# Relative-bias products of an attention layer: 8 block-diagonal 128x128 weights per PSUM bank in place of 32 of 32x32

## The chip, the cores and the metric

The kernel runs on one core of one Trainium2 chip. The metric is the device time of one execution in microseconds, from the first to the last instruction and what lies around them. Before the change three runs took 854.05, 857.74 and 858.89 us; the median, 857.74 us, is what the changed kernel is held against.

## The reference, cut to what matters

Two transformer layers on x of 16 sequences x 256 tokens x 128 features. Layer 0 is a linear scan and a mixture of 8 experts, layer 1 an attention with 16 heads of 8 features and again a mixture of 8 experts. Only the scores of the attention are touched:

```
scores = einsum('bhqd,bhkd->bhqk', q, k)
rel_idx = clip(pos[None, :] - pos[:, None], -32, 32) + 32
rel = rel_emb[rel_idx]
scores = scores + einsum('bhqd,qkd->bhqk', q, rel)
scores = where(causal, scores, -1e18)
attn = softmax(scores)
```

The second einsum is the relative bias. Behind a distance of 32 the bias of a query is one number for all keys, so the kernel computes it apart only for keys within two blocks of 32 positions of the query, and folds the rest into the keys.

## The kernel before, in words

The whole program is written out by hand for five engines with semaphores; each engine's list is executed in the order in which it is written. TensorE's clock, the stages and their places on the time axis: layer 0 to about 256 us (its experts from 73 us on), the projections of the attention to 308 us, the attention to about 590 us, the experts of layer 1 to the end.

**Projections.** `queries_keys_values(c)` (L1954) makes queries, keys and values for eight chunks c of 512 tokens (two sequences). VectorE (`rotated`, L1412), GpSimd (L775) and ScalarE (`high_parts`, L964) rotate them and split each into two bf16 parts, in buffers QR, KR, HI, LO and VT (L220 to L224), and SyncE stores them to DRAM (L549, L551) under the semaphores s_qst. The queries of a pair of sequences come back as QG (L538): four row groups of 32 partitions, each with eight of the pair's 32 heads (16 of each sequence).

**Attention.** Eight pairs of sequences, i = 0 to 7 (`pair`, L2178), each in two rounds of 24 score banks, in six parts of four. `scores` (L1998) makes a bank with products of 32 rows (L2013, L2018), each row group into a bank of its own, and `add_bias` (L2027) adds the bias to it by products with an identity (L2036). In round 1 VectorE takes maxima of the banks (`maxima`, L1457); they go by DMA into the rows of the queries (`move_maxima`, L573). In round 2 the products are made again, and ScalarE exponentiates each bank (`exponentials`, L1011). The score banks are a ring of five.

**The bias.** `relative_scores(i, k, g)` (L1969) makes the bias of pair i in eight banks g = 0 to 7, in PSUM banks 5 and 6 in turn. A bank holds, for the 128 partitions (4 row groups x 32 keys), 512 columns: the 8 heads of the row group x 8 blocks of 32 queries x 8 queries x. For g of 4 and more one block falls away, and 7 blocks are left. For each x and each of the four row groups a there is one product, with a weight of 32x32 that is a window into the table GTB (96 columns long, the same table in each row group):

```
out = bank[5 + g % 2][:, :].rearrange("p (g b x) -> p g b x", g=PH, x=8)[:, :, 0:BLK - kind, :]
queries = QG[k][:, :, :].rearrange("p g (b q) -> p g b q", q=REL)[:, :, kind:BLK, :]
ins = mm(out[rows, :, :, x], GTB[rows, first:first + 32], queries[rows, :, :, q], ...)
```

So 32 products a bank, whose 64 (or 56) columns are read from QG 64 bytes apart and written to the bank 32 bytes apart. VectorE takes each bank out in two bf16 parts (`bias_out`, L1447 and L1449), and a bank of this pair waits until the one two before it is out. The banks of pair 0 are made during the projections, two behind each chunk c from 4 on (L2209 to L2218); those of pair i + 1 between the parts of round 2 of pair i: g 0 ahead of part 0, g 1 behind it, g 2 behind part 1, g 3 behind part 2, g 4 behind part 3, g 5 and g 6 behind part 4, g 7 behind part 5. The weighted values (L2068, L2072) and the weighted relative embeddings (L2097) of pair i - 1 stand between the parts of round 1 of pair i; part 1 of round 2 carries an output projection (`project`, L2108).

**Tables and buffers.** All large buffers are ranges of one SBUF array (`arena`), placed by hand. GTB is written by VectorE in layer 0 (L1404, semaphore s_tb). The projection buffers lay behind everything that the attention keeps (`attn_end`); PT, the array of the exponentials, lies below it.

Of the kernel before, what the change touches and what calls it, by code (L numbers as in the profile page):

```python
# [17 lines left out]
BF16 = mybir.dt.bfloat16  # L18
# [5 lines left out]
P = 128  # L24
B, S, D = 16, 256, 128
TOK = B * S
NT = TOK // P
CH = 512
NC = TOK // CH
TPC = CH // P  # L30
N = 16
H, HD = 16, 8
REL = 32
# [11 lines left out]
BLK = S // REL  # L45
BX = 2 * REL - 1
BQ = 2 * REL
BG = 8
PQ = S + P
PX = PQ + REL  # L50
# [31 lines left out]
def build(nc, A, out):  # L82
    ctx = ExitStack()
    with ctx:
# [3 lines left out]
        def sem(name):  # L88
            return ctx.enter_context(nc.semaphore(name))
# [94 lines left out]
        R = Region(dense_base)  # L184
        RT_1 = R.take(2 * CH).rearrange("p (s n) -> p s n", s=2)
        RT_2 = R.take(2 * CH).rearrange("p (s n) -> p s n", s=2)
        assert R.at <= scan_end

        before_attention = max(scan_end, moe0_end)
# [27 lines left out]
        ropes = R.take(4 * S).rearrange("p (w t) -> p w t", w=4)  # L217
        rel0 = R.take(1)
        relv = R.take(HD)
        QR = R.take(2 * CH).rearrange("p (s n) -> p s n", s=2)  # L220
        KR = R.take(2 * CH).rearrange("p (s n) -> p s n", s=2)
        HI = R.take(2 * QS * CH, BF16).rearrange("p (s w n) -> p s w n", s=QS, w=2)
        LO = R.take(2 * QS * CH, BF16).rearrange("p (s w n) -> p s w n", s=QS, w=2)
        VT = R.take(QS * TPC * H * VW).rearrange("p (s t n) -> p s t n", s=QS, t=TPC)  # L224


        R = Region(attn_end)
# [13 lines left out]
        below = R.take(P)  # L241
        restart = R.take(NE)
        reach = R.take(E * KT).rearrange("p (e k) -> p e k", e=E)
        rows0 = R.take(NT * RW)
        W1S = R.take(W1W)
        cmp, cmpd = [arena[:, R.at + k * LIST * E:R.at + (k + 1) * LIST * E] for k in range(2)]
# [114 lines left out]
        s_cr = sem("s_cr")  # L361
        s_tab = sem("s_tab")
        s_tb = sem("s_tb")
        s_in = [sem("s_in0"), sem("s_in1")]
        s_vin = sem("s_vin")
        s_gen = sem("s_gen")
# [342 lines left out]
        def _(pool):  # L709
# [46 lines left out]
            nc.gpsimd.memset(ACC[:, :, :], 0.0).then_inc(s_zero, 1)  # L756
            pool.wait_ge(s_zero, 1)
            nc.gpsimd.memset(VT[:, :, :, :], 1.0).then_inc(s_vt, 1)
            pool.wait_ge(s_gl1, 16)


# [92 lines left out]
        def _(act):  # L854
# [166 lines left out]
            def rows_out(c):  # L1021
                act.wait_ge(s_back, c + 1)
                for k in range(2):
                    nc.scalar.copy(ROWS[k][:, c * TPC:(c + 1) * TPC, 0:D],
                                   back_bank(c)[:, :].rearrange("p (t d) -> p t d", t=TPC)).then_inc(s_rows, 1)

            exponentials(0)
            def deviations(n, lo, hi):
                act.wait_ge(s_mv, 3 * NC + hi)
# [789 lines left out]
        def _(pe):  # L1819
# [149 lines left out]
            def relative_scores(i, k, g):  # L1969

                if g == 0:
                    pe.wait_ge(s_in[k], (i + 2 - k) * 16)
                if g >= 2:
                    pe.wait_ge(s_bl, i * BG + g - 1)
                elif not isinstance(i, int) or i > 1:
                    pe.wait_ge(s_re, i * 4 - 5 + g)
                elif i == 1:
                    pe.wait_ge(s_bl, BG - 1 + g)
                kind = g // 4
                out = bank[5 + g % 2][:, :].rearrange("p (g b x) -> p g b x", g=PH, x=8)[:, :, 0:BLK - kind, :]  # L1980
                queries = QG[k][:, :, :].rearrange("p g (b q) -> p g b q", q=REL)[:, :, kind:BLK, :]
                for x in range(8):
                    q = g % 4 * 8 + x
                    first = BX - 32 * kind - q
                    for a in range(4):
                        rows = slice(32 * a, 32 * a + 32)
                        ins = mm(out[rows, :, :, x], GTB[rows, first:first + 32], queries[rows, :, :, q],  # L1987
                                 start=True, stop=True, skip_group_check=True)
                ins.then_inc(s_gen, 1)

            def bank_free(i, rnd, r):
# [217 lines left out]
            for c in range(NC):  # L2209
                queries_keys_values(c)  # L2210
                if c + 2 < NC:
                    third_transposes(c + 2)
                if c == 4:
                    pe.wait_ge(s_tab, 16 * 7)
                    pe.wait_ge(s_tb, 1)
                if c >= 4:
                    for g in range(2 * c - 8, 2 * c - 6):
                        relative_scores(0, 0, g)  # L2218
# [286 lines left out]
```

## Time and profile before

| | |
|---|---|
| median of 3 runs | 857.74 us (854.05 to 858.89) |
| the profiled execution, span from first to last instruction | 855.0 us |
| the profiled execution's own time, beside its span | the page gives the span alone; the median of the runs is 2.7 us above it |
| TensorE busy with products | 779.9 us, 91% of the span |
| VectorE busy | 582.9 us, 68% |
| ScalarE busy | 374.3 us, 44% |
| GpSimd busy | 261.3 us, 31% |
| mean granted clock of TensorE | 0.910 |

A product's end is modelled, and products overlap, so a busy TensorE is not TensorE at its peak. The granted clock is 1.00 or 0.50 at any moment (2.4 and 1.2 GHz); a figure between the two is a mean over a stretch. The idle time behind a row is that of the engine just before the instructions of the row, with what ended it.

### The profile page before, as it was taken

The numbers are of one execution on the slowest core, as the hardware profiler recorded it, in microseconds if no ns is written. First come the engines' busy times: TensorE is split into PE (matmuls) and PEld (weight loads), VectorE is DVE, ScalarE is ACT, GpSimd is POOL, SyncE is SP. The second block draws the span as 40 slices with busy tenths as digits, with TensorE's granted clock in tenths as the row PEclk, the third lists the DMA queues.
The fourth block names the chain that finished last, engine by engine and source line by source line (L and its number), as shares of the span: only waits on it lengthen the run. The fifth ranks groups of instructions, "written<-read, shape, count | busy, mean of one in ns | idle before, by whom it ended". The sixth has DMA issues, their size and how long they took to land.

```text
span 855.0 us, 26029 instructions
## 1 busy us (share of the span) xinstructions
PE 779.9 (91%) x10367; PEld 544.8 (64%) x10367; DVE 582.9 (68%) x1640; ACT 374.3 (44%) x731; POOL 261.3 (31%) x258
## 2 busy tenths in 40 slices
PE   5689899999989988999999999988899789999996
PEld 4477556666655545556565566554566679899986
DVE  8487786666687996868788799887554823333315
ACT  3674121222237414364463654746665334445430
POOL 2590000000086530001211112113677524544540
PEclk9797999999998975869887799788999989999999
DMA  7710131427502973233413334322231448888838
GB/s 213 275 51 1 43 133 49 145 71 244 165 1 67 290 216 98 67 62 93 115 30 108 71 88 112 62 46 67 59 99 54 149 125 252 241 237 256 241 111 271
DMA packets 106752, 108.48 MB, mean 127 GB/s; under 512 B 48540, under 2 KB 92524, under 8 KB 105692
## 3 DMA queue, kind: packets, MB, share of 16 engines
q1 hardware_dynamic: 102332, 98.18, 39.5%
q0 software_dynamic: 4320, 8.89, 3.0%
q8 instruction: 73, 1.20, 0.6%
q14 instruction: 27, 0.22, 0.1%
HBM read 82.51 MB, written 44.45 MB: 148 GB/s over the span
## 4 chain that ended last, share of the span: by engine, by line
PE 61%; DVE 16%; DMA 6%; ACT 5%; issue 5%; POOL 4%; SPq 2%; POOLq 0%; DVEq 0%; ACTq 0%
PE bank L2328 7%; PE bank L2338 7%; DVE sb_arena L1457 6%; PE bank L1919 6%; PE bank L1930 6%; PE bank L1931 5%; PE bank L2068 4%; PE bank L1987 4%; PE bank L2013 3%; PE bank L2036 3%; ACT sb_arena L1011 2%; PE bank L2072 2%; PE bank L2248 2%; PE bank L2018 2%; PE bank L2258 2%
## 5 line engine op out<-in xcount | busy, mean ns | idle before, releaser
L1457 DVE TRANSPOSE_TENSOR_REDUCE sb_arena<-bank 128x16 f32<-128x512 f32 x192 | 120.3, 684 | 20.1 <-PE bank L2036 19.0
L1011 ACT ACTIVATE sb_arena<-bank 128x512 f32<-128x512 f32 x192 | 102.0, 628 | 47.8 <-PE bank L2036 47.8
L1102 ACT ACTIVATE sb_arena<-bank,sb_arena 128x256 f32<-128x256 f32 (+1 forms) x160 | 62.2, 448 | 84.7 <-PE bank L2328 84.1
L937 ACT ACTIVATE sb_arena<-bank 128x512 f32<-128x512 f32 x64 | 38.2, 597 | 138.0 <-PE bank L1931 138.0
L842 POOL DMA_INDIRECT expert_results<-sb_arena x71 | 68.1, 960 | 83.9 <-DVE sb_arena L1777 59.7
L1919 PEld LDWEIGHTS bank<-sb_arena 128*128 128x128 f32 x512 | 66.8, 193 | 40.1 <-issue 27.4
L1919 PE MATMUL bank<-sb_arena 128*128 128x128 f32 x512 | 69.5, 279 | 9.0 <-DVE sb_arena L1283 9.0
L1283 DVE TENSOR_TENSOR sb_arena<-sb_arena,bank 128x512 f32<-128x512 f32 x64 | 43.7, 684 | 45.3 <-ACT sb_arena L937 45.2
L2328 PE MATMUL bank<-sb_arena 128*128 128x256 f32 (+1 forms) x320 | 71.0, 366 | 2.5 <-DMA sb_arena<-in_w 1.4
L1347 DVE SCALAR_TENSOR_TENSOR sb_arena<-bank,sb_arena 128x128 f32<-128x128 f32 x256 | 71.6, 343 | 2.0 <-PE bank L1919 1.9
L834 POOL DMA_INDIRECT dispatched_rows<-sb_arena x64 | 63.7, 996 | 22.5 <-issue 17.7
L2338 PE MATMUL bank<-sb_arena 128*128 128x128 f32 x568 | 69.8, 275 | 0.0
L1930 PE MATMUL bank<-sb_arena 128*128 128x512 f32 x128 | 67.4, 609 | 0.0
L2338 PEld LDWEIGHTS bank<-sb_arena 128*128 128x128 f32 x568 | 66.6, 192 | 0.7
L1931 PE MATMUL bank<-sb_arena 128*128 128x512 f32 x128 | 65.9, 597 | 0.0
L2013 PE MATMUL bank<-sb_arena 32*128 32x256 bf16 x512 | 58.5, 307 | 7.2 <-DMA sb_arena<-sb_arena 3.1
L1987 PE MATMUL bank<-sb_arena 32*32 32x56 bf16 (+1 forms) x2048 | 63.9, 275 | 1.1 <-DMA sb_arena<-k_parts 1.0
L768 POOL TENSOR_TENSOR sb_TMP<-sb_arena,sb_GATE 128x256 f32<-128x256 f32 x16 | 11.3, 730 | 173.7 <-DVE sb_arena L1347 173.7
L2328 PEld LDWEIGHTS bank<-sb_arena 128*128 128x128 f32 x320 | 54.5, 194 | 9.2 <-DVE sb_arena L1767 1.7
L1447 DVE CAST sb_arena<-bank 128x512 bf16<-128x512 f32 x64 | 43.6, 681 | 21.4 <-PE bank L1987 20.7
L1987 PEld LDWEIGHTS bank<-sb_arena 32*32 32x32 bf16 x2048 | 52.0, 108 | 7.7 <-issue 3.5
L2068 PE MATMUL bank<-sb_arena 128*9 128x256 f32 x512 | 49.2, 457 | 0.3 <-issue 0.3
(286 smaller groups left out, 1333.4 us busy)
## 6 DMA issues: line engine op xcount, KB each, us to landing
sb_arena<-in_w SPq DMA_DIRECT2D x40, 578.0 KB, 5.1
dispatched_rows<-in_padding SPq DMA_DIRECT2D x8, 2064.0 KB, 9.8
sb_arena<-q_parts SPq DMA_DIRECT2D x8, 512.0 KB, 5.9
sb_arena<-k_parts SPq DMA_DIRECT2D x8, 512.0 KB, 7.1
context_rel<-sb_arena SPq DMA_DIRECT2D x256, 8.0 KB
sb_arena<-expert_results SPq DMA_DIRECT2D x16, 256.0 KB, 6.1
sb_arena<-dispatched_rows SPq DMA_DIRECT2D x31, 129.0 KB, 2.3
q_parts<-sb_arena SPq DMA_DIRECT2D x24, 128.0 KB, 3.1
```

The lines of the kernel that those rows point to most:

```text
L842: nc.gpsimd.indirect_dma_start(yD[:, :], bass.IndirectOffsetOnAxis(ap=rid[:, k, r:r + 1], axis=0), YS[:, k, r, :], None).then_inc(s_yo[k], 16)
L1011: nc.scalar.activation(dst, src, ACT.Exp).then_inc(s_ex, 1)
L1347: ins = v.scalar_tensor_tensor(out=ACC[:, T, :], in0=src[:, t * D:(t + 1) * D], scalar=wstep[:, (j // NC) % 2, T:T + 1], in1=ACC[:, T, :], ...
L1457: v.tensor_reduce(dst.rearrange("p h b -> p (h b)"), ring(i, 1, r)[:, :].rearrange("p (b c) -> p b c", c=32), AX, ALU.max, apply_transpose ...
L1919: ins = mm(bank[4 + j % 4][:, t * D:(t + 1) * D], HM0[:, j % 2, t * P:(t + 1) * P], W0[:, k, 2 * F0:3 * F0], start=True, stop=True)
L1930: mm(bank[j % 2][:, :], W0[:, k, 0:F0], chunk(hT, c), start=True, stop=True)
L1931: mm(bank[2 + j % 2][:, :], W0[:, k, F0:2 * F0], chunk(hT, c), start=True, stop=True).then_inc(s_up[0], 1)
L1987: ins = mm(out[rows, :, :, x], GTB[rows, first:first + 32], queries[rows, :, :, q], start=True, stop=True, skip_group_check=True)
L2013: mm(dst[:, x * S:(x + 1) * S], KG[k][rows, g, 0:P], QG[k][rows, g, :], start=(x == 0), stop=False, skip_group_check=True)
L2068: mm(bank[5 + w % 2][32 * j:32 * j + VW, g * S:(g + 1) * S], VS[:, 2 * s, h, :], PT[:, 2 * h + s, 0:S // UN, :], start=True, stop=False, s ...
L2328: ins = mm(bank[2 * (k % 2) + b // 2][:, b % 2 * GT:b % 2 * GT + n * P], W1[:, k, b * P:(b + 1) * P], XT[:, k % 2, 0:n * P], start=True, s ...
L2338: ins = mm(bank[6 + k % 2][:, r * D:(r + 1) * D], HMT[:, k % 2, b, r * P:(r + 1) * P], W1[:, k, I1 + b * D:I1 + (b + 1) * D], start=(b == ...
```

## The change

Each bank of the bias takes 8 products in place of 32: a weight of 128x128 holds the 32x32 window four times, on its diagonal, and zeros elsewhere. 64 such weights, one for each position of the window, are built once by GpSimd in a new array `windows` of 128 x 64 x 128 bf16: one fill with zeros, and, when GTB is there (s_tb), four copies, one for each row group, that read overlapping windows of GTB. TensorE waits for the copies (s_win) where it waited for s_tb. The array needs 16 KB in each partition; it takes the place of `rows0`, which is used from the last pair on, and where the projection buffers lay before. QR, KR, HI, LO and VT move below, into the range that PT takes later; so ScalarE, before the first exponential, now waits until all stores from them are done (s_qst).

```diff
+SL = BX + REL + 1
...
         RT_2 = R.take(2 * CH).rearrange("p (s n) -> p s n", s=2)
+        RT_end = R.at
...
+        projections_end = R.at
+        R = Region(RT_end)
+        VT = R.take(QS * TPC * H * VW).rearrange("p (s t n) -> p s t n", s=QS, t=TPC)
         QR = R.take(2 * CH).rearrange("p (s n) -> p s n", s=2)
         KR = R.take(2 * CH).rearrange("p (s n) -> p s n", s=2)
         HI = R.take(2 * QS * CH, BF16).rearrange("p (s w n) -> p s w n", s=QS, w=2)
         LO = R.take(2 * QS * CH, BF16).rearrange("p (s w n) -> p s w n", s=QS, w=2)
-        VT = R.take(QS * TPC * H * VW).rearrange("p (s t n) -> p s t n", s=QS, t=TPC)
+        assert R.at <= early
...
+        assert R.at >= projections_end
+        windows = arena[:, R.at:R.at + BQ * P // 2].bitcast(BF16).rearrange("p (m x) -> p m x", x=P)
+        assert BQ * P // 2 <= NT * RW
         rows0 = R.take(NT * RW)
...
             nc.gpsimd.memset(VT[:, :, :, :], 1.0).then_inc(s_vt, 1)
+            nc.gpsimd.memset(windows[:, :, :], 0.0).then_inc(s_win0, 1)
+            pool.wait_ge(s_win0, 1)
+            pool.wait_ge(s_tb, 1)
+            for a in range(4):
+                rows = GTB[REL * a:REL * a + REL, 0:REL]
+                sliding = bass.AP(rows.tensor, rows.offset, [list(rows.ap[0]), [1, BQ], [1, REL]])
+                nc.gpsimd.tensor_copy(windows[REL * a:REL * a + REL, :, REL * a:REL * a + REL], sliding
+                                      ).then_inc(s_win, 1)
+                pool.wait_ge(s_win, a + 1)
             pool.wait_ge(s_gl1, 16)
...
+            for k in range(QS):
+                act.wait_ge(s_qst[k], 16 * QD * len(range(k, NC, QS)))
             exponentials(0)
...
                     first = BX - 32 * kind - q
-                    for a in range(4):
-                        rows = slice(32 * a, 32 * a + 32)
-                        ins = mm(out[rows, :, :, x], GTB[rows, first:first + 32], queries[rows, :, :, q],
-                                 start=True, stop=True, skip_group_check=True)
+                    ins = mm(out[:, :, :, x], windows[:, first, :], queries[:, :, :, q],
+                             start=True, stop=True, skip_group_check=True)
...
                     pe.wait_ge(s_tab, 16 * 7)
-                    pe.wait_ge(s_tb, 1)
+                    pe.wait_ge(s_win, 4)
```

TensorE's list in round 2 of pair 1, before: L1987 is the bias of the next pair, L2013 the scores, L2036 their bias, L2047 a transpose of the maxima, L2108 the output projection.

```order
L1987 MATMUL bank<-sb_arena 32x64 x32
L2013 MATMUL bank<-sb_arena 128x256 x8
L2036 MATMUL bank<-sb_arena,sb_identb 32x2x64 x32
L2047 MATMUL bank<-sb_ident,sb_arena 128x128
L1987 MATMUL bank<-sb_arena 32x64 x32
```

The same place in the changed program (19 lines further down in the file):

```order
L2006 MATMUL bank<-sb_arena 128x64 x8
L2032 MATMUL bank<-sb_arena 128x256 x8
L2055 MATMUL bank<-sb_arena,sb_identb 32x2x64 x32
L2066 MATMUL bank<-sb_ident,sb_arena 128x128
L2006 MATMUL bank<-sb_arena 128x64 x8
```

Nothing changes its place on TensorE; a bank of the bias has a quarter of the products, of four times the rows each. The second place is GpSimd's list in layer 0: L756 and L758 fill the accumulator and VT, L768 and L772 are the residual behind the experts. Before:

```order
L747 TENSOR_TENSOR sb_X<-sb_X,sb_TMP 128x512 x2
L756 MEMSET sb_arena 128x4096
L758 MEMSET sb_arena 128x1728
L768 TENSOR_TENSOR sb_TMP<-sb_arena,sb_GATE 128x256 x2
L772 TENSOR_TENSOR sb_X<-sb_X,sb_TMP 128x512
```

And changed:

```order
L757 TENSOR_TENSOR sb_X<-sb_X,sb_TMP 128x512 x2
L766 MEMSET sb_arena 128x4096
L768 MEMSET sb_arena 128x1728
L769 MEMSET sb_arena 128x8192
L775 COPY sb_arena<-sb_arena 32x64x32 x4
L787 TENSOR_TENSOR sb_TMP<-sb_arena,sb_GATE 128x256 x2
L791 TENSOR_TENSOR sb_X<-sb_X,sb_TMP 128x512
```

One fill and four copies now stand ahead of the residual that follows the experts of layer 0.

## Rows read from the trace of the kernel before

**Rows 1.** The page, part 1: busy time, share of the span, instructions.
```profile
PE 779.9 (91%) x10367; PEld 544.8 (64%) x10367; DVE 582.9 (68%) x1640; ACT 374.3 (44%) x731; POOL 261.3 (31%) x258
```
**Rows 2.** The page, part 5: the bias products, and VectorE's first reading of them.
```profile
L1987 PE MATMUL bank<-sb_arena 32*32 32x56 bf16 (+1 forms) x2048 | 63.9, 275 | 1.1 <-DMA sb_arena<-k_parts 1.0
...
L1447 DVE CAST sb_arena<-bank 128x512 bf16<-128x512 f32 x64 | 43.6, 681 | 21.4 <-PE bank L1987 20.7
```
**Rows 3.** The chain of waits, 270 to 600 us: start us, us, what.
```profile
286.92 1.93 PE bank L1987 x64
...
293.80 1.00 PE bank L1987 x32
...
443.00 1.61 PE bank L1987 x64
```
**Rows 4.** Timeline, ScalarE in round 2 of pair 3: start, us, in brackets idle before.
```profile
435.42 2.13 ACT L1011 ACTIVATE sb_arena<-bank 128x512 f32<-128x512 f32 x4 [0.22 <-PE bank L2036]
...
438.25 2.08 ACT L1011 ACTIVATE sb_arena<-bank 128x512 f32<-128x512 f32 x4 [0.70 <-PE bank L2036]
...
445.93 2.09 ACT L1011 ACTIVATE sb_arena<-bank 128x512 f32<-128x512 f32 x4 [0.76 <-PE bank L2036]
```
**Rows 5.** Timeline, ScalarE in round 2 of pair 0.
```profile
340.94 2.18 ACT L1011 ACTIVATE sb_arena<-bank 128x512 f32<-128x512 f32 x4 [0.56 <-PE bank L2036]
343.88 2.10 ACT L1011 ACTIVATE sb_arena<-bank 128x512 f32<-128x512 f32 x4 [0.77 <-PE bank L2036]
```
**Rows 6.** Windows of 10 ns, L1987 alone: PE (in flight), PEld, clock, DMA.
```profile
433.77:433.78 0.01, 0.01 (x9) 0.01 (x4) 1.00 0.00 0
...
433.88:433.89 0.01, 0.01 (x9) 0.01 (x4) 1.00 0.00 0
...
330.69:330.70 0.01, 0.01 (x9) 0.01 (x4) 0.50 0.00 0
...
330.80:330.81 0.01, 0.01 (x9) 0.01 (x4) 0.50 0.00 0
```
**Rows 7.** Line L2018, all: duration ns min/median/max, first and last start.
```profile
L2018 PEld LDWEIGHTS bank<-sb_arena x512: 90/93/147, 313.5 to 586.8; 32*128 32x128 bf16 x171
L2018 PE MATMUL bank<-sb_arena x512: 214/224/310, 313.5 to 586.8; 32*128 32x128 bf16 x171
```
**Rows 8.** Timeline, TensorE in round 2 of pair 3.
```profile
437.44 0.26 PEld L2018 LDWEIGHTS bank<-sb_arena 32*128 32x128 bf16 x16 [0.21 <-issue]
437.44 0.43 PE L2018 MATMUL bank<-sb_arena 32*128 32x128 bf16 x16
```
**Rows 9.** GpSimd by line: busy us, mean ns, idle before.
```profile
L768 POOL TENSOR_TENSOR sb_TMP<-sb_arena,sb_GATE 128x256 f32<-128x256 f32 x16 | 11.3, 730 | 173.7 <-DVE sb_arena L1347 173.7
...
L793 POOL COPY sb_arena<-sb_arena 32x1024 f32<-32x1024 f32 x8 | 8.4, 1048 | 63.4 <-ACT sb_arena L1011 63.4
...
L756 POOL MEMSET sb_arena<- 128x4096 f32 x1 | 3.5, 3509 | 0.0
```
**Rows 10.** Timeline, VectorE without and beside a fill by GpSimd.
```profile
57.06 1.10 DVE L1171 TENSOR_SCALAR sb_XN<-sb_X,sb_MV,sb_RSTD 128x128 f32<-128x128 f32 x4
...
63.38 2.24 DVE L1171 TENSOR_SCALAR sb_XN<-sb_X,sb_MV,sb_RSTD 128x128 f32<-128x128 f32 x4
```
**Rows 11.** Timeline: SyncE behind the stores, and ScalarE's first exponential.
```profile
318.16 0.36 SPq L568 DMA_DIRECT2D sb_arena<-v_rows  x1
...
330.12 2.07 ACT L1011 ACTIVATE sb_arena<-bank 128x512 f32<-128x512 f32 x4 [20.75 <-PE bank L2036]
```
**Rows 12.** Timeline, the first exponentials of round 2 of pairs 1, 5 and 6.
```profile
364.12 2.09 ACT L1011 ACTIVATE sb_arena<-bank 128x512 f32<-128x512 f32 x4 [0.83 <-PE bank L2036]
...
503.02 2.08 ACT L1011 ACTIVATE sb_arena<-bank 128x512 f32<-128x512 f32 x4 [0.83 <-PE bank L2036]
...
534.69 2.09 ACT L1011 ACTIVATE sb_arena<-bank 128x512 f32<-128x512 f32 x4 [0.83 <-PE bank L2036]
```
**Rows 13.** Windows, all engines: PE, PEld, DVE, ACT, POOL, then clock, DMA, GB/s.
```profile
444.00:446.00 2.00, 2.00 (x87) 1.45 (x78) 1.97 (x4) 1.24 (x4) 0.70 (x1) 0.62 0.15 20
```

More of the change, by code:

```diff
@@ L363, in build @@
         s_tb = sem("s_tb")
+        s_win0 = sem("s_win0")
+        s_win = sem("s_win")
         s_in = [sem("s_in0"), sem("s_in1")]
```

## The prediction

> **What bounds the kernel now.** I read the page first: TensorE is busy 91% of the span [rows 1], but that is an average over stages, so the stage of the change has to be read by itself. The page's groups give the bias products (L1987) 63.9 us in 2048 instructions, about 1.0 us for each of the 64 banks, and VectorE's first reading of the banks waited 20.7 us for them [rows 2]. Then the chain of waits from 270 to 600 us: it runs through L1987 again and again, with 1.93 and 1.00 us in the projections and 1.61 us for g 5 and g 6 of pair 3 [rows 3]. So the products are on the path at places. How much of that can be taken away is decided by who takes over, and for this I read ScalarE's timeline in round 2.
>
> Round 2 is a chain of six groups of four exponentials of some 2.1 us each. Between them ScalarE idles 0.22 us where the next scores wait only for banks that it frees itself, but 0.70 us where TensorE makes g 1, a projection and g 2 in between, and 0.76 us where it makes g 5 and g 6 [rows 4]. The other two gaps are like the first, so ScalarE is close to the bound itself: shorter bias products can shorten those two gaps and no more. At the lower clock a gap that waits for no bias is 0.56 us, and the last one 0.77 us [rows 5]. Round 1 holds no bias products and keeps its length.
>
> **What one bank costs, before and after.** Windows of 10 ns show how L1987 proceeds: the number in flight steps up by a further four at 433.77 and again at 433.88 us, so four products, one for each row group, start together, and 110 ns later the next four: eight steps, 0.88 us a bank. The same step takes 110 ns at a granted clock of 0.50 [rows 6]. So it is neither the array's clock nor the number of instructions that sets it; something at a fixed rate does, 64 columns in 110 ns. Two things are special in these products: four row groups write one PSUM bank, and their columns lie 64 bytes apart in SBUF and 32 bytes apart in the bank. The change takes the first away and keeps the second.
>
> The new product has no row in this trace. Its bounds: **110 ns** if the spacing of the columns sets the pace, as then nothing changes; and **36 ns**, from L2018, whose sixteen 128-column products run in four row groups into four banks. They take 0.43 us at full clock [rows 8], of which one product takes 0.214 [rows 7], so three steps take 0.22 us, 72 ns for 128 columns. I take 40 ns, near L2018, because there too all 128 rows of the array work and 128 partitions are written at once; a bank then takes 0.32 us, 0.56 us less. The weight of 128 columns costs nothing beside it: bf16 weights of that width load in 93 ns, beside the products before them [rows 7].
>
> The Trainium skill, "TensorEngine Tiling (Array Packing)", section "Restrictions and Gotchas", says that different row tiles cannot access one PSUM bank at the same time. By that rule the 110 ns are four turns of some 27 ns, and the sum stays as below, since ScalarE caps it. The trace bears it out as far as the factor of four goes; no run here shows it alone.
>
> **The sum.** *Attention.* In pairs 2 to 6 the gap before the third group goes from 0.70 to 0.22 us: 0.48 us. The banks g 1 and g 2 give 1.1 us, more than enough. The last gap, 0.76 us, falls to 0.56 us at the lower clock or 0.22 at the upper: 0.20 or 0.54 us. The mean clock there is 0.62 [rows 13], so it lies between. Pairs 0 and 1 run round 2 at the lower clock for the most part, and give 0.21 us each or, at the upper, as much as the others. Low end 5 x 0.68 + 2 x 0.21 = 3.8 us, high end 7 x 1.02 = 7.1; I take the middle, 5.4 us. *Projections.* The pieces of 1.93 and 1.00 us, three banks, could give 1.7 us; VectorE, reading the banks in 0.68 us steps [rows 2], takes over, so I take 1.3 us (ends 0 and 1.7).
>
> *Edits at nothing.* The fill of `windows` and its four copies: 8192 elements of two bytes against 3.5 us for 4096 of four, so 3.5 to 7.0 us, and 1.0 to 2.1 us a copy [rows 9]; together at most 15 us in GpSimd's idle 173.7 us before L768 [rows 9]. If that cover were gone, TensorE would meet it at 286.92 us, where the first bias bank starts [rows 3], 150 us after the copies. The fill can hold VectorE: four L1171 took 2.24 us beside one, 1.10 without [rows 10]. One such collision costs 1.1 us; I take none, as no L1171 follows. ScalarE's new wait: SyncE already waits for the same stores, passes at 318.16 us, and the first exponential starts at 330.12 us [rows 11], so 12 us of cover; without it each late microsecond of stores would be one. Moved buffers: the same transfers on the same queues, at other addresses.
>
> Sum against the profiled span: 855.0 - 5.4 - 1.3 = 848.3 us. The median of the runs is 2.7 us above that span, so **851.0 us**.
>
> **The rivals.** *Nothing gained.* The spacing of the columns sets the 110 ns; eight products of 110 ns take the 0.88 us that 32 took. For it: the pace does not follow the granted clock [rows 6]. Against: a factor of exactly four over L2018's pace would be chance. Time: 857.7 us. The Trainium skill, "SBUF — State Buffer", the box on cachelines in the section "Door 1: The DMA port swizzle", says that PSUM has lines of 8 bytes and that writes that are not side by side slow products down much; the mechanism is this rival's. Rows 6 agree with that as well as with the other rule, and no row tells them apart.
>
> *Slower.* Where TensorE goes from 32x32 products to another shape, its weight loads idle 0.21 us for no cause shown, as ahead of L2018 [rows 8]; from L2036 to L1987 there is no change of shape now. The 128x128 products bring one ahead of g 3, g 4, g 5 and g 7. If the pace stays at 110 ns, nothing pays for it: 4 x 0.21 x 7 = 5.9 us, 863.6 us. It decides only if the new pace is above about 85 ns, where eight steps no longer win back 0.21 us, and if ScalarE's waits do not cover it.
>
> *The clock holds.* The granted clock falls late in round 2 (0.62 as a mean over 444 to 446 us [rows 13]) and comes back in the weighted values. From the first exponential of pair 1 to that of pair 5 are 138.9 us, 34.7 a pair; from pair 5 to pair 6 it is 31.7 [rows 12], the pair with the shortest stretch at the lower clock. Products over the full array may keep the clock up: 4 x 3.0 = 12 us, and with 5 us of the gain above, 840 us. Against: they are shorter, and TensorE then waits more for ScalarE.
>
> *The change doesn't do what it says*: the order of the built program shows 8 products a bank, so this has no chance of its own.
>
> **How the numbers follow.** A measurement of this kernel can tell about 0.5% from no change: below 853.4 is faster, above 862.0 slower. Forecast 0.42, nothing gained 0.30, the clock holds 0.17, slower 0.11. The forecast's own ends are 857.7 - 7.1 - 1.7 = 849 and 857.7 - 3.8 = 854, so some fifth of it falls within 0.5%. Faster: 0.42 x 0.8 + 0.17 = 0.51; slower 0.13, with a little of nothing gained; the same 0.36. The range, 840 to 861 us, takes in the forecast, nothing gained and half of the clock's case; it leaves out that case's other half and the slower rival, 0.2 together.
>
> **What would show it.** Right: L1987's successor has 512 products, starts some 40 ns apart, and about 0.35 us a bank; ScalarE's gaps before the third and sixth group fall to 0.22 to 0.56 us; VectorE's 20.7 us for the bias shrinks to under half; the periods between first exponentials fall by about 0.7 us. Nothing gained: starts 110 ns apart, gaps as now. Slower: idle of 0.2 us ahead of g 3, g 4, g 5, g 7 and gaps above 0.8 us. The clock: no 0.50 between 440 and 560 us, periods of 32 us or less. The prediction is wrong if the gaps shrink and the periods do not, or if the first exponential waits for stores.

## The result, and the profile after

The changed kernel takes 860.56 us (median of 20 runs, 856.74 to 865.61) against 858.37 us of the kernel before in runs taken beside it: a ratio of 1.0044, 95% interval 1.0024 to 1.0064. It is slower by 0.4%, inside what I called no change and on the other side from the forecast of 851.0 us. The profiled execution has a span of 858.0 us (855.0 before) and took 859.95 us in all, so this document compares it with 855.0 in the same way as the prediction did. Three runs on record, two of the kernel before and one of an edited kernel, that lie more than about 1.5% above the fastest of their kernel are left out of all means and ratios below.

The page of the changed kernel, part 1 and two groups of part 5, which answer to [rows 1, 2]:

```profile
PE 779.6 (91%) x8831; PEld 542.7 (63%) x8831; DVE 589.8 (69%) x1640; ACT 373.8 (44%) x731; POOL 274.2 (32%) x263
...
L2006 PE MATMUL bank<-sb_arena 128*128 128x56 bf16 (+1 forms) x512 | 61.8, 282 | 2.3 <-DMA sb_arena<-k_parts 2.3
...
L1468 DVE CAST sb_arena<-bank 128x512 bf16<-128x512 f32 x64 | 43.6, 681 | 22.6 <-PE bank L2006 22.1
```

A quarter of the bias products is left, 512 for 2048, and they keep TensorE nearly as busy as before: 61.8 us for 63.9. VectorE's wait for them has not shrunk either, 22.1 us for 20.7. The timeline of TensorE in round 2 of pair 3 (start, us) and windows of 10 ns in its first group (the number in brackets behind PE's time counts products in flight) show why:

```profile
437.37 1.04 PE L2006 MATMUL bank<-sb_arena 128*128 128x64 bf16 x8
```
```profile
437.44:437.45 0.01, 0.01 (x1) 1.00 0.00 0
437.45:437.46 0.01, 0.01 (x2) 1.00 0.00 0
...
437.55:437.56 0.01, 0.01 (x2) 1.00 0.00 0
437.56:437.57 0.01, 0.01 (x3) 1.00 0.00 0
```

One product starts at 437.45 us, the next at 437.56: 110 ns, exactly the step that four small products took together [rows 6]. A bank costs what it cost. ScalarE's timeline in round 2 of pair 3, to be read beside [rows 4]:

```profile
444.10 2.09 ACT L1030 ACTIVATE sb_arena<-bank 128x512 f32<-128x512 f32 x4 [0.61 <-PE bank L2055]
...
452.10 2.10 ACT L1030 ACTIVATE sb_arena<-bank 128x512 f32<-128x512 f32 x4 [0.77 <-PE bank L2055]
```

The third group's gap fell from 0.70 to 0.61 us, the sixth's stayed where it was, 0.77 for 0.76. Forecast were 0.22 and 0.22 to 0.56. The period from one pair's first exponential to the next did fall, as forecast, from 34.1 to 33.4 us as a mean over pairs 1 to 6; but with the old 32 products and the rest of the change it is 33.5 and 33.6 us in the kernels below, so the 8 products are not what this shows.

So no gain of note, but where does the loss come from? The first exponential stands at 338.71 us, 330.12 before. Going back through the milestones, the delay is there before the attention begins, and the chain of waits of the changed kernel between 55 and 85 us (start us, us, what) names its largest piece:

```profile
63.37 1.20 DVE sb_XN L1192 x2
64.58 0.63 issue
65.20 7.03 DVE sb_XN L1192
72.23 0.04 issue
72.28 1.12 PE bank L1853 x4
```

One TENSOR_SCALAR of 128x128 takes 7.03 us. The timeline of GpSimd at that place, and all four of that line between 62 and 75 us with minimum, median and maximum in ns:

```profile
63.60 1.54 POOL L768 MEMSET sb_arena<- 128x1728 f32 x1
65.07 7.07 POOL L769 MEMSET sb_arena<- 128x8192 bf16 x1
```
```profile
L1192 DVE TENSOR_SCALAR sb_XN<-sb_X,sb_MV,sb_RSTD x4: 340/1571/7020, 63.3 to 65.2; 128x128 f32<-128x128 f32 x4
```

The instruction starts at 65.2 us, just behind the start of the new fill of `windows`, and ends at 72.23, just behind its end. The same row of the kernel before, which the prediction did not use, holds the warning:

```profile
L1171 DVE TENSOR_SCALAR sb_XN<-sb_X,sb_MV,sb_RSTD x4: 329/908/1666, 63.4 to 65.3; 128x128 f32<-128x128 f32 x4
```

The sum of 2.24 us in [rows 10] is not four instructions slowed to twice their time. One of them, 1.67 us long, stood until the 1.54 us fill that began at 63.69 us was over; the third queued behind it.

A second, smaller loss is ScalarE's own. Its timeline ahead of the first exponential:

```profile
337.41 1.28 ACT L1030 ACT_TABLE_LOAD   x1 [21.14 <-PE bank L2055]
338.71 2.07 ACT L1030 ACTIVATE sb_arena<-bank 128x512 f32<-128x512 f32 x4
```

Before, the table of the exponential was loaded at 308.09 us, during the wait. Now the load stands directly ahead of the first exponential: in the built program three of the four waits (`[waits s_qst2,s_r2,s_qst1]`, of which s_r2 is that for the scores) stand ahead of the load, so it starts only when the scores are there.

### The profile page after: what moved, and what is told of

Same layout as the page of the kernel before. It is cut to its first block, busy times and chain, and to the rows that moved or that the text cites. A ratio compares the mean times of both kernels' runs of the same rounds, so it can differ in the third digit from the quotient of the medians.

```text
span 858.0 us, 22965 instructions
## 1 busy us (share of the span) xinstructions
PE 779.6 (91%) x8831; PEld 542.7 (63%) x8831; DVE 589.8 (69%) x1640; ACT 373.8 (44%) x731; POOL 274.2 (32%) x263
## 4 chain that ended last, share of the span: by engine, by line
PE 60%; DVE 19%; DMA 5%; ACT 5%; issue 4%; POOL 3%; SPq 2%; POOLq 0%; DVEq 0%; ACTq 0%
PE bank L2347 7%; DVE sb_arena L1478 7%; PE bank L2357 7%; PE bank L1951 6%; PE bank L1940 6%; PE bank L1952 6%; PE bank L2087 4%; PE bank L2006 4%; PE bank L2032 3%; ACT sb_arena L1030 3%; PE bank L2055 3%; PE bank L2277 3%; PE bank L2091 2%; PE bank L2267 2%; PE bank L2037 2%
## 5 line engine op out<-in xcount | busy, mean ns | idle before, releaser
L2006 PE MATMUL bank<-sb_arena 128*128 128x56 bf16 (+1 forms) x512 | 61.8, 282 | 2.3 <-DMA sb_arena<-k_parts 2.3
L1468 DVE CAST sb_arena<-bank 128x512 bf16<-128x512 f32 x64 | 43.6, 681 | 22.6 <-PE bank L2006 22.1
L2006 PEld LDWEIGHTS bank<-sb_arena 128*128 128x128 bf16 x512 | 49.7, 117 | 11.0 <-issue 8.9
L1798 DVE TENSOR_TENSOR sb_arena<-bank,sb_arena 128x256 f32<-128x256 f32 (+1 forms) x40 | 15.8, 394 | 46.2 <-PE bank L2357 46.2
L2087 PE MATMUL bank<-sb_arena 128*9 128x256 f32 x512 | 47.0, 438 | 0.4 <-issue 0.4
```

The source lines that it names most:

```text
L2006: ins = mm(out[:, :, :, x], windows[:, first, :], queries[:, :, :, q], start=True, stop=True, skip_group_check=True)
L2087: mm(bank[5 + w % 2][32 * j:32 * j + VW, g * S:(g + 1) * S], VS[:, 2 * s, h, :], PT[:, 2 * h + s, 0:S // UN, :], start=True, stop=False, s ...
```

## The experiments

All kernels are edits of the changed one, and line numbers move by up to five. Four things had to be told apart: what the fill costs, what the table load costs, what the products are worth by themselves, and what sets their pace. The columns of the table: when the fill starts, the longest VectorE instruction that meets it, the first exponential (all three of the profiled execution), and the time against the kernel before. Differences in us in the text are of the means of the runs; they and the ratios differ by up to 0.2%, or 2 us, and where that matters both are told. The profile is of one execution each, and a first exponential alone scatters: it is 3.0 us apart in the changed kernel and the one with the old products, whose fills hold VectorE alike.

| kernel | fill, us | held, us | first exp, us | ratio, 95% interval |
|---|---|---|---|---|
| before | none | 1.67 (old fill) | 330.12 | 1 |
| changed | 65.07 | 7.02 | 338.71 | 1.0044 (1.0024 to 1.0064) |
| late fill | 128.78 | 7.03 | 342.91 | 1.0075 (1.0039 to 1.0110) |
| late fill, early table | 130.05 | 7.02 | 344.19 | 1.0081 (1.0049 to 1.0113) |
| old products | 64.58 | 7.02 | 335.70 | 1.0066 (1.0033 to 1.0099) |
| late fill, old products | 127.48 | 7.02 | 342.81 | 1.0118 (1.0073 to 1.0163) |
| hidden fill | 182.13 | none | 330.75 | 0.9951 (0.9920 to 0.9982) |
| hidden fill, early table | 182.24 | none | 329.89 | 0.9941 (0.9909 to 0.9974) |
| the same, old products | 181.70 | none | 330.97 | 0.9990 (0.9954 to 1.0026) |
| the same, 8 products, neighbouring output columns | 183.94 | none | 331.54 | 1.0049 (1.0021 to 1.0078) |
| the same, 8 products, neighbouring query columns | 183.39 | none | 330.12 | 0.9986 (0.9954 to 1.0019) |
| the same, 8 products, both neighbouring | 182.03 | none | 328.63 | one run, 856.93 us |
| the same, old products, both neighbouring | 184.02 | none | 332.19 | one run, 865.08 us |
| changed, fill in eight pieces | 66.65 | 1.66 | 334.54 | one run, 859.35 us |

**The fill behind the bias table.**

```diff
+            pool.wait_ge(s_tb, 1)
             nc.gpsimd.memset(windows[:, :, :], 0.0).then_inc(s_win0, 1)
             pool.wait_ge(s_win0, 1)
-            pool.wait_ge(s_tb, 1)
```

> GpSimd's fill of the windows with zeros starts only when the bias table is there (about 126 us in place of 65 us); nothing else is changed. Theory A (the fill holds VectorE): the 128x64 TENSOR_TENSOR of layer 0 that took 6.77 us is back near 0.21 us, the first exponential comes at 331 to 333 us instead of 338.7, and the time falls to 853 to 856 us, 0.994 to 0.998 of the kernel before. Rival B (the delay of layer 0 is taken up later by the attention, whose clock gives it back): the first exponential is as early, but the time stays at 858 to 861 us, ratio 1.001 to 1.005. Rival C (the fill holds VectorE wherever it lies, here in the first layer's mixture of experts): a VectorE instruction of 5 us or more stands beside the fill at its new place, and both the first exponential and the time stay as in the changed kernel.

My theory A failed in its numbers, and rival C held. VectorE in layer 0 was free again (its four TENSOR_SCALARs took 2.24 us, as before), but the fill had only found another victim. GpSimd's and VectorE's timeline of this kernel:

```profile
128.78 6.92 POOL L770 MEMSET sb_arena<- 128x8192 bf16 x1 [62.31 <-DVE sb_arena L1425]
```
```profile
128.73 7.03 DVE L1376 COPY sb_arena<-sb_arena 128x64 f32 x1
135.97 1.28 DVE L1304 TENSOR_TENSOR sb_arena<-sb_arena,bank 128x512 f32<-128x512 f32 x2 [0.21 <-DVE sb_arena L1376]
```

A COPY of 64 columns, 0.19 us by itself, took 7.03 us. What stands behind it on VectorE, the sums of the experts' outputs, waits for it, and the first exponential came later than in the changed kernel.

**Early table.** One exponential of a constant, ahead of ScalarE's three new waits:

```diff
+            nc.scalar.activation(warm[:, :], epsc[:, :], ACT.Exp)
             for k in range(QS):
                 act.wait_ge(s_qst[k], 16 * QD * len(range(k, NC, QS)))
```

> As the kernel with the late fill, and one exponential of a 128x1 constant ahead of ScalarE's three new waits, so that the table is loaded before them. Theory A: the 1.28 us table load stands near 316 us, 0 us of it lies ahead of the first exponential, which comes 1.3 us sooner than with the late fill alone; the time falls by 1.0 to 1.5 us more. Rival B (the start of the attention is not what sets its end): the first exponential is 1.3 us sooner and the time differs by under 0.5 us.

The load did move ahead of the wait. The first exponential did not come sooner (344.19 us for 342.91), and the time did not fall: it is 0.9 us longer than with the late fill alone, with an interval of 2.8 to either side, and the collision of the fill was still there. Nothing on the price follows from this run.

**The old products in the changed kernel.**

```diff
-                    ins = mm(out[:, :, :, x], windows[:, first, :], queries[:, :, :, q], ...)
+                    for a in range(4):
+                        rows = slice(32 * a, 32 * a + 32)
+                        ins = mm(out[rows, :, :, x], GTB[rows, first:first + 32], queries[rows, :, :, q], ...)
```

> The changed kernel with the old products: 32 of 32x32 in a bank, read from the table as before; fill, copies, moved buffers and waits stay. Theory A (8 products run no faster than 32, the column rate sets both): each bank's products take 1.04 us as before, the time is that of the changed kernel within 1.5 us, so 858 to 862 us, ratio 1.002 to 1.006. Rival (the 8 products do save time, and the fill hides it): the time is 4 to 6 us longer than the changed kernel's, 863 to 867 us, ratio 1.009 or more. Rival (the large products cost something): shorter than the changed kernel, ratio under 1.001.

> The old products, 32 in a bank, with the late fill. Beside the kernel with the late fill and the 8 products it gives the price of the products once more, away from the collision of the fill. Theory A: within 1.5 us of that kernel. Rival (8 products save 110 ns minus something each): 4 to 6 us longer than that kernel. With theory A on the fill: 853 to 857 us, ratio 0.994 to 0.999.

A bank of 64 columns a product costs 1.04 us either way; small differences are left, as g 7 of pair 3 with 0.93 us for 1.10. Against the changed kernel, each held against its own runs of before, the old products are 2.9 us longer (difference of the means; 95% interval 0.0 to 5.8); against the late fill 4.8 us longer (1.3 to 8.3). So theory A, within 1.5 us, does not hold: the 8 products are worth something, and the loss of the change lies elsewhere.

**The fill hidden.** With the victim known, a place could be chosen where VectorE has none: in the loop of the first layer's experts it only runs instructions that read a PSUM bank.

```diff
+            pool.wait_ge(s_acc[0], 4 * NC + 4)
             nc.gpsimd.memset(windows[:, :, :], 0.0).then_inc(s_win0, 1)
```

> GpSimd's fill waits until the third pair of experts of the first layer's mixture is under way (about 186 us), where VectorE runs only instructions that read a PSUM bank, and the copies follow it; nothing else is changed. The late fill moved the collision, it did not remove it: a 128x64 COPY from SBUF to SBUF took 7.03 us beside the fill at 128.8 us. Theory A (an SBUF-to-SBUF TENSOR_SCALAR or COPY of VectorE that meets the fill waits for its end; instructions that read a bank do not): no VectorE instruction over 1.3 us between 180 and 205 us, the first exponential at 331 to 333 us (330.12 in the kernel before, and 1.28 us of table load), and the time 1.5 to 4 us under the changed kernel's, a ratio of 0.997 to 1.002 to the kernel before. Rival B (the fill holds any VectorE instruction): one of 6 to 7 us stands beside it, the first exponential comes at 338 us or later and the ratio is 1.004 to 1.008. Rival C (what costs time is not the late start but the products or the moved buffers): first exponential at 331 to 333 us, ratio still 1.003 to 1.006.

VectorE's timeline while the fill runs, 182.13 to 189.05 us, and ScalarE's ahead of the first exponential:

```profile
182.96 0.69 DVE L1305 TENSOR_TENSOR sb_arena<-sb_arena,bank 128x512 f32<-128x512 f32 x1 [0.89 <-ACT sb_arena L957]
183.56 1.12 DVE L1369 SCALAR_TENSOR_TENSOR sb_arena<-bank,sb_arena 128x128 f32<-128x128 f32 x4
```
```profile
329.45 1.28 ACT L1031 ACT_TABLE_LOAD   x1 [20.73 <-PE bank L2056]
330.75 2.08 ACT L1031 ACTIVATE sb_arena<-bank 128x512 f32<-128x512 f32 x4
```

Both lines keep the times that they have without a fill beside them (0.69 and 1.12 us), the first exponential is back, and the kernel is 0.5% faster than before: theory A, at more than it had said. From 3.1 us above the kernel before (1.4 to 4.7, by the means) to 2.2 us below it (0.2 to 4.3): **the fill at its old place cost some 5 us**, the difference of the two (5.3, from 2.7 to 7.9; by the ratios 8). The copies, which move with the fill, delayed no such instruction at their old place: the COPY at 133.45 us took its 0.19 us, and what follows it reads a bank.

> As the kernel with the hidden fill, and one exponential of a 128x1 constant ahead of ScalarE's three new waits. Theory A: the table load stands off the path, the first exponential at 329.5 to 331.5 us, the time 0.3 to 1.5 us under that of the hidden fill alone, ratio 0.995 to 1.001. Rival (the second kernel of the first call showed the right thing, the table load does not matter): the same time within 0.3 us, although the first exponential is 1.3 us sooner.

ScalarE's timeline with the early table:

```profile
308.67 1.28 ACT L1048 ACT_TABLE_LOAD   x1
309.96 0.20 ACT L1048 ACTIVATE sb_warm<-sb_epsc 128x1 f32<-128x1 f32 x1
329.89 2.08 ACT L1032 ACTIVATE sb_arena<-bank 128x512 f32<-128x512 f32 x4 [19.72 <-PE bank L2058]
```

The load is off the path. The time is 2.2 us less than with the hidden fill alone, with an interval of 2.4 to either side: 1.28 us lies in it, and so does nothing (by the ratios 0.9 us). This is the fastest kernel of the study, 853.32 us in the median.

> Hidden fill, early table, and the old products (32 of 32x32 in a bank). What is left of the change is then the moved buffers, their waits, the fill and the copies. Theory A (the products gain only the 0.1 us by which one gap of each pair of batches shrank, 0.70 to 0.72 us against 0.61 to 0.64): 0.5 to 1.5 us longer than with the 8 products, and the ratio to the kernel before is 0.998 to 1.002. Rival (the products gain what was forecast): 5 to 7 us longer, ratio 1.003 or more. Rival (the moved buffers cost something by themselves): ratio 1.003 or more, but within 1.5 us of the 8 products.

With the old products and everything else of the change in place the ratio is 0.9990: the moved buffers, the waits, the copies and a hidden fill cost nothing that can be measured (2.2 us at most, by the interval). The 8 products are worth 4.3 us here (1.7 to 7.0, difference of the means). That is above the 0.5 to 1.5 us of theory A, which counted only the 0.1 us by which one gap had shrunk. The forecast's 6.7 us for the products lies just inside this interval; this difference and the two of the old products above, weighted by their intervals, give 3.9 us (2.2 to 5.6).

**What sets the pace.** Two spacings were taken away, one by one: that of the output columns in the bank (the result stays the same, as VectorE reads the bank with a stride) and that of the query columns in SBUF. The second takes the wrong queries into each product, so the kernels with neighbouring query columns leave the right biases out; the number and size of their instructions stay.

```diff
-  bank[5 + g % 2][:, :].rearrange("p (g b x) -> p g b x", g=PH, x=8)
+  bank[5 + g % 2][:, :].rearrange("p (x g b) -> p g b x", g=PH, x=8)
...
-  QG[k][:, :, :].rearrange("p g (b q) -> p g b q", q=REL)
+  QG[k][:, :, :].rearrange("p g (q b) -> p g b q", q=REL)
```

> Hidden fill, early table, 8 products, and the output of each product now lies in 56 or 64 neighbouring columns of its bank in place of every eighth; VectorE reads the bank with a stride when it copies it out, so the result is the same. Theory A (the stride of the output columns sets 110 ns for a product): 56 to 64 columns at 2.4 GHz come to 27 ns and at 1.2 GHz to 53 ns, the x8 group falls from 1.04 to 0.3 to 0.6 us, the gaps of the third group shrink or the VectorE copies grow by less, and the time falls by 2 to 6 us against the early-table kernel. Rival B (the stride of the queries sets it): 1.04 us as before and no gain. Rival C (each product waits for its weights, 95 to 209 ns a load): 1.04 us as before and no gain with either stride removed. If VectorE's strided reading costs more than its writing gained, the time rises: 224 pairs of instructions by 0.1 us or more.

> Hidden fill, early table, 8 products; the 56 or 64 moving columns of a product are now runs of 7 or 8 neighbouring columns of the query tile in place of every 32nd column. It takes the wrong queries into each product, so the biases are not those of the reference; the number and the size of all instructions are kept. The output columns, every eighth of the bank, did not set the pace: with neighbouring ones a group of 8 products still took 1.04 us. Theory A (the stride of the moving columns sets 110 ns a product at either clock): the group of 8 falls to 0.3 to 0.7 us, the 0.62 us gap of the exponentials falls towards 0.22, and the time falls by 2 to 6 us. Rival B (the 128x128 weight load sets it, about 110 ns a product): still 1.04 us, and no change of the time. Rival C (either stride alone is enough to slow it): still 1.04 us here, and less only with both removed.

> As the last, and the output in neighbouring columns too (the wrong queries again). Theory A (moving stride alone): the same pace as with neighbouring moving columns alone, 0.3 to 0.7 us a group. Rival B (weight loads): 1.04 us. Rival C (either stride): 0.3 to 0.7 us here, 1.04 in the last.

> Both strides removed, but the old 32 products of 32x32 (the wrong queries again). If a bank takes one row group of the old products at a time, so that 32 products cost four times 8, the x32 group takes at least 32 times 27 ns, 0.85 us, at 2.4 GHz, where the 8 large ones take 0.3 to 0.7. If the four row groups run beside each other, it takes what the 8 large ones take, within 0.15 us. If the weight loads set the pace, 1.04 us in both.

TensorE's timelines, one group of 64 columns at a granted clock of 1.00 each: output columns side by side; query columns side by side; both; both with the old products.

```profile
433.33 1.04 PE L2009 MATMUL bank<-sb_arena 128*128 128x64 bf16 x8
```
```profile
428.75 0.62 PE L2009 MATMUL bank<-sb_arena 128*128 128x64 bf16 x8
```
```profile
430.57 0.41 PE L2009 MATMUL bank<-sb_arena 128*128 128x64 bf16 x8
```
```profile
433.26 0.41 PE L2011 MATMUL bank<-sb_arena 32*32 32x64 bf16 x32
```

The spacing of the queries sets the 110 ns: without it a group takes 0.62 us. The spacing in the bank is the next limit, hidden behind the first: without both, 0.41 us. And 32 small products take the same 0.41 us as 8 large ones, so four row groups that write one bank do not wait for each other at this clock, and the weight loads, the same in all three kernels of 8 products, did not set the 110 ns. At a granted clock of 0.50 the two differ: the last bank made in round 2 of pair 1 (56 columns a product) takes 0.61 us with 8 products and 0.79 us with 32.

So theory A of the first of these runs fell, that of the second held for the pace, and neither for the time. Neighbouring output columns left each group of products at 1.04 us and cost 10.6 us against the early-table kernel (8.5 to 12.7; by the ratios 9). VectorE's strided reading of the banks is not what it pays for: a CAST takes 681 ns with and without.

Neighbouring query columns took the bias products from 61.7 to 44.9 us of TensorE, and the time is 2.9 us above the early-table kernel's when each is held against its own runs of before (-0.1 to 6.0): no gain. ScalarE's gap before the third group, which had been 0.62 to 0.64 us in pairs 2 to 6, shows why. In pair 3 it fell to 0.34 us; in the other four it grew to between 1.69 and 1.73. Pair 2, with the window of 2 us ahead of it (behind the five engines stands the granted clock), and pair 3:

```profile
398.00:400.00 2.00, 2.00 (x42) 1.83 (x23) 0.83 (x2) 1.82 (x4) 0.00 (x0) 0.58 0.32 74
402.02 2.07 ACT L1032 ACTIVATE sb_arena<-bank 128x512 f32<-128x512 f32 x4 [1.73 <-PE bank L2058]
```
```profile
432.70 1.16 PE L2130 MATMUL bank<-sb_arena 128*128 128x128 f32 x8
435.22 2.08 ACT L1032 ACTIVATE sb_arena<-bank 128x512 f32<-128x512 f32 x4 [0.34 <-PE bank L2058]
```

Ahead of the third group TensorE makes the output projection, L2130. In pair 3 it ran at a granted clock of 1.00, in 1.16 us; in pair 2 the clock fell to 0.50 while it ran, and it took 1.96 us. In pairs 4, 5 and 6 the clock fell as it began or while it ran, and it took 1.81 to 2.08 us. In the early-table kernel the clock was still 1.00 there in all five pairs, and it took 1.16 us each time. The third gaps of pairs 2 to 6 add up to 7.2 us, and to 3.1 us in the early-table kernel: what the shorter products gave, the lower clock took back. The sixth gap stays at 0.77 or 0.78 us even with both spacings gone, where the two banks g 5 and g 6 take 1.03 us together for 1.73, so the bias products do not set it. With neighbouring output columns the third gap also grew, to between 1.71 and 1.95 us in pairs 2, 3 and 6.

With both spacings gone one run took 856.93 us, and with the old products 865.08 us. The windows of 330 to 590 us, the attention, show the clock as a mean: early table, neighbouring output, neighbouring queries, both.

```profile
330.00:590.00 260.00, 246.12 (x5536) 149.90 (x5535) 218.08 (x436) 145.04 (x261) 44.79 (x41) 0.86 0.31 74
```
```profile
330.00:590.00 260.00, 250.94 (x5417) 150.42 (x5417) 207.80 (x400) 136.62 (x244) 39.24 (x35) 0.77 0.30 70
```
```profile
330.00:590.00 260.00, 245.78 (x5499) 145.44 (x5491) 213.26 (x422) 142.43 (x258) 41.78 (x38) 0.83 0.31 74
```
```profile
330.00:590.00 260.00, 247.74 (x5450) 140.86 (x5448) 208.98 (x412) 138.62 (x252) 39.78 (x36) 0.77 0.31 73
```

In the profiled executions of the eleven kernels that keep the output spacing, the kernel before and the one with neighbouring queries among them, this clock lies between 0.82 and 0.86; the 0.86 is the early-table kernel's shortest run. In the three with neighbouring output columns it is 0.76 or 0.77, and in the same 260 us they finish less, 400 to 412 VectorE instructions. So a lower mean clock goes with neighbouring output columns; why, these runs do not tell.

**The fill in eight pieces at its old place.**

```diff
-            nc.gpsimd.memset(windows[:, :, :], 0.0).then_inc(s_win0, 1)
-            pool.wait_ge(s_win0, 1)
+            for piece in range(8):
+                nc.gpsimd.memset(windows[:, 8 * piece:8 * piece + 8, :], 0.0).then_inc(s_win0, 1)
+            pool.wait_ge(s_win0, 8)
```

> The changed kernel, with the fill at its old place (65 us) cut into 8 pieces of 0.9 us; the table load is left where it was. Theory A (VectorE waits for the end of one GpSimd instruction, then gets its turn): the longest of the four TENSOR_SCALARs takes at most 1.9 us in place of 7, and the first exponential comes at 331 to 335 us. Rival (GpSimd keeps what it holds from piece to piece): one VectorE instruction of 5 us or more, the first exponential at 338 us or later.

GpSimd's and VectorE's timeline, and the four TENSOR_SCALARs:

```profile
66.65 7.43 POOL L770 MEMSET sb_arena<- 128x1024 bf16 x8
```
```profile
67.03 0.80 DVE L1310 TENSOR_TENSOR sb_arena<-sb_arena 128x64 f32<-128x64 f32 x1
```
```profile
L1193 DVE TENSOR_SCALAR sb_XN<-sb_X,sb_MV,sb_RSTD x4: 340/1258/1660, 64.9 to 66.8; 128x128 f32<-128x128 f32 x4
```

No TENSOR_SCALAR stands longer than 1.66 us, and that one is beside the old 1.54 us fill; the TENSOR_TENSOR queues behind the last of them. VectorE's turn comes at the end of a piece, and the first exponential comes at 334.54 us, both as theory A had them. One run only: 859.35 us, so the time of this form is not settled.

## Why the prediction was wrong

**The pace of a product (step "I take 40 ns").** Measured 110 ns. Both ends of the bounds stood in the text; I took the wrong one, because L2018 was the nearest row in the shape of the array, while its columns lie side by side. The row nearest in what mattered was L1987 itself, whose step of 110 ns at either clock [rows 6] already spoke of something outside the array. The factor of four, which I held against that reading, was not there: 110 ns over L2018's 36 is a factor of three, and with both spacings gone 32 and 8 products take 0.41 us alike at a granted clock of 1.00. So the rival "nothing gained" was right on the mechanism, with SBUF's side first and the bank's side second.

I had leaned on the Trainium skill, "TensorEngine Tiling (Array Packing)", section "Restrictions and Gotchas", by which different row tiles cannot access one PSUM bank simultaneously. The runs differ at a granted clock of 1.00: 0.41 us for four row tiles into one bank, 0.41 us for the full-array products in their place. The box on cachelines in "SBUF — State Buffer", section "Door 1: The DMA port swizzle", gives SBUF lines of 16 bytes and PSUM lines of 8; the runs agree in that spacing costs on both sides, 1.04 to 0.62 us for the SBUF side and 0.62 to 0.41 us for the bank's, once the first is gone; the size of a line no run here shows. I had cited it for the bank alone.

**The gain of the attention and the projections (-5.4 and -1.3 us).** Mis-sized: 4.3 us in place of 6.7 (1.7 to 7.0), as the difference between 8 and 32 products with the fill hidden; 3.9 (2.2 to 5.6) with the two other pairs of kernels. It did not come the way that I had worked out, the step from shorter products to shorter gaps of ScalarE. The third gap gives 0.1 us in each of pairs 2 to 6, 0.5 us in all, and the sixth nothing. The products themselves take 2.1 us less of TensorE (61.8 for 63.9), which lies within the interval of 1.7 to 7.0; that this is the gain is not shown. Nor would the pace of 40 ns have brought the forecast: with both spacings gone the sixth gap stayed at 0.77 us, and with neighbouring queries the third grew in four of five pairs, as the clock fell at the projection ahead of it. I had reckoned the third gap at the upper clock throughout.

**The fill "at nothing".** This step gave the sign. I had the number of elements and the idle time of GpSimd right (3.5 to 7.0 us, measured 6.92 to 7.07), and bounded a collision at 1.1 us from the sum of four instructions. The price of a collision is what is left of the fill when VectorE's instruction arrives, here 7.03 us for 0.3. And "no L1171 follows" was not so: the fourth started 0.1 us behind the fill's start. Some 5 us of the time were lost by it (2.7 to 7.9).

The Trainium skill, "SBUF — State Buffer", section "Who interferes with whom", says that VectorE in a two-port mode, which `copy` and `tensor_scalar` can enter, contends with GpSimd, and that whoever issues first holds the ports for its whole instruction. The trace agrees: TENSOR_SCALAR 7.02 us and COPY 7.03 us beside the fill, and 0.69 and 1.12 us as always for the instructions that read a bank. On who issues first the rows do not decide: the TENSOR_SCALAR starts 0.13 us behind its fill, the COPY 0.05 us ahead of its own, and both stand until the fill ends. I had not weighed this rule.

**ScalarE's wait "at nothing".** The cover of 12 us was there for the stores, and no trace shows ScalarE waiting for them. What I missed is that the new waits took the table load along with them: 1.28 us directly ahead of the first exponential. By the times it is worth 2.2 us (0.9 by the ratios), with an interval that takes in nothing; only its place is shown.

**The moved buffers at nothing.** Nothing speaks against it: 0.9990, with 0.9954 to 1.0026.

**The rivals.** "Slower" had the sign and the wrong mechanism: the idle before the weight loads of the bias did grow, from 3.5 to 8.9 us in all where nothing shown ends it, but the gaps before the exponentials of pairs 1 to 6 did not pass 0.83 us (in the kernel before 0.90), and the 8 products are a gain with the fill hidden. So this idle was not what decided. "The clock holds" did not come: the mean clock of the profiled execution is 0.908, before 0.910, and between 330 and 590 us 0.85, before 0.83.

So the change is a gain of some 4 us from the products, a loss of some 5 us to the fill and, less certain, of some 2 us to the table load. Undoing both losses gives 0.9941 of the time before. The three prices are differences along one chain of kernels, so that they add up to the measured 3.1 us is no test of them. That the time lies in the range, and close to that of the rival "nothing gained", is luck: a gain and two losses nearly cancel.

## What to carry to other kernels

Before a setup instruction of GpSimd is costed at nothing, list what VectorE runs beside it: one SBUF-to-SBUF COPY or TENSOR_SCALAR on the path pays for the rest of GpSimd's instruction, so place long fills beside work that reads PSUM, and ask the trace for minimum and maximum of a row, as a sum of four hides one that stood still. When products run at a step that does not follow the clock, look at the spacing of their columns first; fewer and larger products keep the spacing. Read a gap in every repetition: one pair said 0.34 us, the four others 1.7. When an engine gets a new wait, look at the built order for a table load that the wait holds back.

## What the runs showed of the hardware

Columns 64 bytes apart in SBUF and 32 bytes apart in PSUM cost 110 ns for 64 columns at a granted clock of 1.00 and of 0.50 alike. With the query columns side by side a group of 8 products takes 0.62 us at 1.00 and 1.06 us at 0.50; with both sides so, 0.41 and 0.64 us. Shorter products did not shorten the attention: with neighbouring queries the granted clock fell to 0.50 at the output projection in four of five pairs, where it had been 1.00, and its eight f32 products took 1.81 to 2.08 us for 1.16. With neighbouring output columns the mean clock between 330 and 590 us was 0.76 or 0.77, for 0.82 to 0.86 in the other kernels, even where groups still took 1.04 us. What decides the clock there stays open.
